# First attention of a four-layer block: two heads at a time, halves of the array for scores and values

### What is the reference?

```python
q = einsum('oc,bcn->bon', Wq, layernorm(x))       # 512 x 512
k, v = split(einsum('oc,bcm->bom', Wkv, context), 2, axis=1)
sim = einsum('bhdi,bhdj->bhij', q, k)             # 8 heads, 512 x 512 each
attn = softmax(sim, axis=-1)
out = einsum('bhij,bhdj->bhid', attn, v)
x = x + einsum('oc,bcn->bon', Wout, out) + bout
```

### What does the change do?

`attention(nc, 0, ...)` is replaced by a new function, `first_attention`. Two heads share 128 partitions, head 2u in rows 0 to 63 and head 2u+1 in rows 64 to 127, as the projection leaves them; so no stacking DMAs are there. A step is one chunk of 128 keys for two heads; a batch has 16 steps, all batches 256. In a step PE runs, for each half of the rows, four score matmuls (high x high, low x high, high x low, and `shift` x `row` for the maxima) and one rough-score matmul eight steps ahead. The probabilities stay fp32; the values are fp32 too, 64 columns a head, and the two heads write the two halves of `ps_o`. The sums are no longer a by-product: POOL adds up the probabilities over a head's four chunks, and every eight steps one group of fp32 matmuls with ones (`sum_up`) finishes them. They are inverted in a compact form through DRAM. Loops over batches are written out in full.

The core of the diff (in it `STEPS` is 16, `T` 256, `AHEAD` 8, `RING` 6, `ROWS` 3, `HG` 4, `TILES` 12; `HALVES` are the slices of rows 0 to 63 and 64 to 127):

```diff
-def attention(nc, layer, x_all, stats, mv, rstd, d):
+def first_attention(nc, x_all, stats, mv, rstd, d):
...
+            def place_maxima(v):
+                sp.wait_ge(maxrow, v + 1)
+                need(sp, scores, KD * (v - ROWS + 1))
+                for i in range(2):
+                    at = DH0 * i
+                    sp.dma_start(row[at:at + 1, v % ROWS, :], max_rows[KD * i:KD * i + KD, v % 2, :]).then_inc(rows_in, 16)
+
+            def compact_sums(g):
+                sp.wait_ge(sums_kept, g + 1)
+                need(sp, compact_in, 16 * g)
+                for hh in range(HG):
+                    at = P // HG * hh
+                    sp.dma_start(sums_d[hh:hh + 1, :], sums[at:at + 1, :]).then_inc(sums_out, 16)
+                sp.wait_ge(sums_out, 16 * HG * (g + 1))
+                need(sp, inverse_out, 16 * g)
+                sp.dma_start(compact[:, :], sums_d[:, :].rearrange("h (p n) -> (h p) n", n=N16)).then_inc(compact_in, 16)
+
+            def spread_inverse(g):
+                sp.wait_ge(recip, g + 1)
+                need(sp, inverse_in, 16 * HG * g)
+                sp.dma_start(inverse_d[:, :].rearrange("h (p n) -> (h p) n", n=N16), compact[:, :]).then_inc(inverse_out, 16)
+                sp.wait_ge(inverse_out, 16 * (g + 1))
+                need(sp, normalised, 2 * g)
+                for hh in range(HG):
+                    sp.dma_start(inverse[HALVES[hh % 2], hh // 2, :], inverse_d[hh:hh + 1, :].to_broadcast([DH0, D])).then_inc(inverse_in, 16)
+
             load_context(1)
+            place_maxima(0)
+            load_context(2)
+            for s in range(T):
+                g = s // 8 - 1
+                if s % KD == 2 and s // KD + 1 < KD * B:
+                    place_maxima(s // KD + 1)
+                if s % 8 == 4 and g >= 0:
+                    compact_sums(g)
...
+            def add_up(s):
+                v, j = s // KD, s % KD
+                if j == 0:
+                    return
+                pool.wait_ge(exped, s + 1)
+                total = added_up[:, v // 2 % 2, 2 * (v % 2):2 * (v % 2) + 2, :]
+                if j == 1:
+                    need(pool, summed, v // 2 - 1)
+                    first = probs[:, (s - 1) % RING, :, :]
+                else:
+                    pool.wait_ge(added, added_by(s - 1))
+                    first = total
+                pool.tensor_tensor(total, first, probs[:, s % RING, :, :], ALU.add).then_inc(added, 1)
+
...
+            def max_products(i):
+                n, u, t = i // STEPS, i % STEPS // KD, i % KD
+                need(pe, maxed, i)
+                if t == 0:
+                    pe.wait_ge(evac_high, 8 * n + 2 * u + 2)
+                for half, rows in enumerate(HALVES):
+                    last = nc.tensor.matmul(ps_max[:, half, :], qk_h[rows, n % 2, 2 * u, P * t:P * t + P], qk_h[rows, n % 2, 2 * u + 1, :],
+                                            start=True, stop=True)
+                last.then_inc(max_scores, 1)
+
...
+            def score_products(s):
+                n, u, j, v = s // STEPS, s % STEPS // KD, s % KD, s // KD
+                need(pe, exped, s)
+                if j == 0:
+                    pe.wait_ge(rows_in, 32 * (v + 1))
+                    pe.wait_ge(lows, 8 * n + 2 * u + 2)
+                q_h, q_l = qk_h[:, n % 2, 2 * u, :], qk_l[:, n % 2, 2 * u, :]
+                k_h, k_l = (a[:, n % 2, 2 * u + 1, P * j:P * j + P] for a in (qk_h, qk_l))
+                for m, (a, b) in enumerate(((k_h, q_h), (k_l, q_h), (k_h, q_l), (shift[:, :], row[:, v % ROWS, :]))):
+                    for half, rows in enumerate(HALVES):
+                        last = nc.tensor.matmul(ps_st[:, half, :], a[rows, :], b[rows, :], start=m == 0, stop=m == 3)
+                last.then_inc(scores, 1)
+
+            def weigh_values(s):
+                n, u, j, v = s // STEPS, s % STEPS // KD, s % KD, s // KD
+                pe.wait_ge(exped, s + 1)
+                if j == 0:
+                    need(pe, kept, v - 1)
+                    pe.wait_ge(v_out, KD * n + KD)
+                for half, rows in enumerate(HALVES):
+                    h = 2 * u + half
+                    last = nc.tensor.matmul(ps_o[rows, v % 2, :], values[:, n % 2, j, DH0 * h:DH0 * h + DH0], probs[:, s % RING, half, :],
+                                            start=j == 0, stop=j == KD - 1)
+                last.then_inc(weighted, 1)
+
+            def sum_up(g):
+                pe.wait_ge(added, 6 * g + 6)
+                pe.wait_ge(maxrow, min(2 * g + 4, KD * B))
+                need(pe, sums_kept, g)
+                for hh in range(HG):
+                    at = P // HG * hh
+                    last = nc.tensor.matmul(ps_tr[at:at + P // HG, :], ones[:, :], added_up[:, g % 2, hh, :], start=True, stop=True)
+                last.then_inc(summed, 1)
+
...
+            for s in range(T):
+                n, r = s // STEPS, s % STEPS
+                score_products(s)
+                if s + AHEAD < T:
+                    max_products(s + AHEAD)
+                if s % KD == 1 and s // KD + 1 < KD * B:
+                    transpose_maxima(s // KD + 1)
+                if s > 0:
+                    weigh_values(s - 1)
+                if r < TILES and n + 1 < B:
+                    if r > 0:
+                        tile_left(pe, n + 1, r - 1)
                     else:
+                        need(pe, residual, n - 1)
+                    project(n + 1, r, ps_misc[:, :])
+                if r >= TILES and n > 0:
+                    if r == TILES:
+                        if n + 1 < B:
+                            tile_left(pe, n + 1, TILES - 1)
+                        else:
+                            pe.wait_ge(residual, n - 1)
+                    project_out(n - 1, r - TILES)
+                if s % 8 == 3 and s > 8:
+                    sum_up(s // 8 - 1)
+            weigh_values(T - 1)
...
+            def exponential(s):
+                act.wait_ge(scores, s + 1)
+                if s >= RING:
+                    act.wait_ge(weighted, s - RING + 1)
+                    act.wait_ge(added, added_by(s - RING))
+                act.activation(probs[:, s % RING, :, :], ps_st[:, :, :], ACT.Exp).then_inc(exped, 1)
...
+            def maxima(i):
+                v = i // KD
+                dve.wait_ge(max_scores, i + 1)
+                if i % KD == 0:
+                    need(dve, tposed, v - 1)
+                dve.tensor_reduce(negmax[:, v % 2, :, i % KD], ps_max[:, :, :], AX.X, ALU.max, negate=True).then_inc(maxed, 1)
...
+            def invert(g):
+                dve.wait_ge(compact_in, 16 * (g + 1))
+                dve.reciprocal(compact[:, :], compact[:, :]).then_inc(recip, 1)
...
-        attention(nc, 0, x_all, stats, mv, rstd3, d)
+        first_attention(nc, x_all, stats, mv, rstd3, d)
```

More of the change, by code:

```diff
@@ L243, in over_batches @@
         turn((B - 2 + q, q))
-def attention(nc, layer, x_all, stats, mv, rstd, d):
[L255 to L268, removed]
+def first_attention(nc, x_all, stats, mv, rstd, d):
+    STEPS = 16
+    T = STEPS * B
+    AHEAD = 8
+    RING = 6
+    ROWS = 3
+    HG = 4
+    GROUPS = 2 * B
+    TILES = 12
+    FIRST = 6
+    N16 = HG * D // P
+    HALVES = (slice(0, DH0), slice(DH0, P))
@@ L360, in tile_left, with added_by @@
         def tile_left(eng, n, t):
[L362 to L385, removed]
+            need(eng, lows, 8 * n + min(t + 1, 8))
+            need(eng, v_out, KD * n + max(t - 7, 0))
+        def added_by(s):
+            return 3 * (s // KD) + max(1, s % KD)
         @block.sync
@@ L692, in take_out @@
-            def take_out(n, h):
-                if not L0 and h % 2 != 1:
-                    return
-                u = h if L0 else h // 2
-                half = slice(64 * (u % 2), 64 * (u % 2) + 64)
-                slot = (u // 2) % 2
-                need(act, weighted, KD * (H * n + h) + KD)
-                need(act, pair_done, PAIRS * n + u // 2 - 1)
-                act.activation(sums[half, slot, :], ps_o[64:128, u % 2, :], ACT.Copy)
-                act.activation(plain[half, slot, :], ps_o[0:64, u % 2, :], ACT.Copy).then_inc(o_out, 1)
@@ new lines, in _ @@
+            input_highs(1)
+            for s in range(T):
+                n, r = s // STEPS, s % STEPS
+                exponential(s)
+                if s % 8 == 4 and s > 8:
+                    keep_sums(s // 8 - 1)
+                if s % KD == 1 and s > KD:
+                    take_out(s // KD - 1)
+                if r < TILES and n + 1 < B:
+                    evacuate(n + 1, r, ps_misc[:, :])
+                if r == 13 and n + 2 < B:
+                    input_highs(n + 2)
+            take_out(KD * B - 1)
@@ new lines, in _ @@
+            for t in range(8):
+                low(0, t, first_bank(t))
+            norm(1)
+            for i in range(AHEAD):
+                maxima(i)
+                if i == KD - 1:
+                    keep_rows(0)
+            for s in range(T):
```

(13 more changed lines are left out.)

561 lines of the change are left out of this document (127 added, 434 removed).

### What did one profiled run look like?

The page is one execution under the profiler, slowest core; times in us unless marked ns, Lnnn a source line. Parts: engine busy times, 40 slices in busy tenths (PEclk is TensorE's granted clock), DMA queues, the critical chain, the costliest instruction groups (busy, mean ns, idle before and its releaser), DMA issues. The chain is left out here.

```text
span 2740.8 us, 37682 instructions
## 1 busy us (share of the span) xinstructions
PE 2109.5 (77%) x10966; PEld 911.8 (33%) x10966; DVE 1942.6 (71%) x2956; ACT 1534.1 (56%) x2567; POOL 1453.4 (53%) x1205
## 2 busy tenths in 40 slices
PE   2999999999999930699984888888884206999980
PEld 0444444444444410244431222222223103555540
DVE  5888888888888858767655777777753734666656
ACT  2988889888888821545432566666654003444430
POOL 1777777777777720366633222222203475777760
PEclk8999999999999975899997899999995658999995
DMA  4333222323223142600002222222211005666647
GB/s 135 62 62 63 61 54 50 73 53 70 54 50 65 28 181 73 192 1 1 1 1 59 36 56 59 57 56 56 56 28 69 1 1 179 196 190 204 200 140 307
DMA packets 197765, 224.73 MB, mean 82 GB/s; under 512 B 41675, under 2 KB 163019, under 8 KB 194425
## 3 DMA queue, kind: packets, MB, share of 16 engines
q1 hardware_dynamic: 174496, 184.01, 27.0%
q0 software_dynamic: 17408, 33.67, 3.8%
q10 hardware_dynamic: 5720, 5.45, 0.6%
HBM read 129.94 MB, written 59.41 MB: 69 GB/s over the span
## 5 line engine op out<-in xcount | busy, mean ns | idle before, releaser
L455 POOL TENSOR_TENSOR a_p_l<-a_probs,a_p_h 128x512 f16<-128x512 f32 x512 | 588.1, 1157 | 236.9 <-ACT a_p_h L690 228.3
L1275 DVE TENSOR_REDUCE a_negmax<-a_ps_max 128x1 f32<-128x512 f32 x512 | 333.2, 684 | 118.8 <-PE a_ps_max L1123 115.1
L1222 ACT ACTIVATE a_probs<-a_ps_st 128x512 f32<-128x512 f32 x512 | 288.9, 595 | 196.4 <-PE a_ps_st L1144 193.8
L754 DVE TENSOR_REDUCE a_negmax<-a_ps_max 128x1 f32<-128x512 f32 x512 | 339.8, 684 | 45.9 <-PE a_ps_max L559 41.1
L684 ACT ACTIVATE a_probs<-a_ps_st 128x512 f32<-128x512 f32 x512 | 293.9, 592 | 92.6 <-PE a_ps_st L43 76.9
L690 ACT ACTIVATE a_p_h<-a_probs 128x512 f16<-128x512 f32 x512 | 320.3, 626 | 0.8
L789 DVE RECIPROCAL a_sums<-a_sums 128x128 f32<-128x128 f32 x256 | 236.2, 936 | 9.9 <-ACT a_plain L702 9.9
L559 PE MATMUL a_ps_max<-a_k_hh,a_q_hl 128*128 128x512 f16 x512 | 196.5, 385 | 36.6 <-DMA a_k_lo<-a_qk_l 35.6
L1123 PE MATMUL a_ps_max<-a_k_st,a_q_st 96*128 96x512 f16 x512 | 201.8, 395 | 9.8 <-DVE a_negmax L1275 6.2
L1144 PE MATMUL a_ps_st<-a_q_st,a_k_st 97*128 97x512 f16 x512 | 196.8, 387 | 8.0 <-ACT a_probs L1222 2.5
L43 PE MATMUL a_ps_st<-a_q_hl,a_k_hh 128*128 128x512 f16 x512 | 194.9, 381 | 10.0 <-ACT a_probs L684 9.9
(11 more groups left out here) (408 smaller groups left out, 4631.5 us busy)
## 6 DMA issues: line engine op xcount, KB each, us to landing
s_raw<-in_guT SPq DMA_DIRECT2D x32, 768.0 KB, 5.6
a_k_hh<-a_qk_h SPq DMA_DIRECT2D x64, 256.0 KB, 5.0
m_y_tok<-f_nothing SPq DMA_DIRECT2D x16, 1024.0 KB, 10.3
c_yg<-m_y_tok SPq DMA_DIRECT2D x16, 1024.0 KB, 9.0
a_ctx_in<-in_ctx SPq DMA_DIRECT2D x32, 256.0 KB, 2.7
a_q_hl<-a_qk_h SPq DMA_DIRECT2D x32, 256.0 KB, 4.4
a_q_hm<-a_qk_h SPq DMA_DIRECT2D x32, 256.0 KB, 5.0
a_q_hl<-a_qk_l SPq DMA_DIRECT2D x32, 256.0 KB, 5.0
```

Of the source, the lines that this page charges most:

```text
L455: pool.tensor_tensor(p_l[:, h % 2, j, :], probs[:, h % RAWS, j, :], p_h[:, h % 2, j, :], ALU.subtract).then_inc(p_split, 1)
L754: dve.tensor_reduce(negmax[:, h % 2, t:t + 1], ps_max[:, t % 2, :], AX.X, ALU.max, negate=True).then_inc(maxed, 1)
L1222: act.activation(probs[:, s // HG % 3, s % HG, :], ps_st[:, s % 2, :], ACT.Exp, scale=DH1 ** -0.5).then_inc(exped, 1)
L1275: dve.tensor_reduce(negmax[:, g % 2, at:at + 1], ps_max[:, i % 2, :], AX.X, ALU.max, negate=True).then_inc(maxed, 1)
```

### How long did it take before?

| | us |
|---|---|
| median of 3 runs | 2748.59 (2745.42 to 2748.62) |
| the profiled execution | 2742.61 |
| its span, first to last instruction | 2740.8 |
| first attention, from the first projection matmul to the last residual | 32.7 to 991.9 of the span |
| of these, PE's main loop, from the first score matmul | from 63.9 |

### What did the forecast say?

PE (TensorE) was taken as the bound. Start 54, loop 798 and end 18 give 870 us instead of 991.9, 122 less; with 20 for waits, -102: 2640 profiled, 2647 us median. Range 2576 to 2775.

### What happened to the run time?

The kernel now needs 4.1% less time.

The changed kernel takes 2634.28 us (median; 2634.05 to 2635.58), the kernel before, run beside it, 2747.02 us: a ratio of 0.959 [0.957, 0.961].

What follows compares the result with a forecast made beforehand.

Steps and rivals of the forecast that it cites:

- Scores and rough scores: Ten 64-row matmuls a step on PE, in five pairs, each pair running at once: 5 x 0.215 = 1.08 us.
- the lower bound: Score pairs on PE: 0.215 us a pair if both run at once, against 0.43 one after the other.
- rival 1: Score pairs on PE: the row halves run one after the other, 275 us, time 2922; chance 0.09.
- rival 2: Score pairs run together, but the next pair's weight load isn't hidden: 0.10 us a pair, 128 us, time 2775; chance 0.09.
- Values: Two fp32 matmuls of 64 columns a step in the column halves: 0.10 to get in plus 1.00, so 1.10 us.
- The barest step: PE step with only scores, rough scores and values: 1.08 + 1.10 = 2.18 us.
- The other terms: PE additions in some steps: projection 0.745 us (180), output matmul 0.98 (60), transpose 0.21 (63), `sum_up` 1.10 (31).
- The allowance for waits: Unseen PE waits in the loop: half of the earlier 4.8% share, 2.5% of 798, 20 us.
- the 6 us from the profiled execution to the median: Whole kernel: the median of the runs was taken to stand 6 us above the profiled execution.
- Start and end: First attention's ends: first score at 54 us instead of 63.91, and 18 us after the loop.
- Other engines: 1024 columns take DVE 1.22, ACT 1.03, POOL 2.35 us; none was expected to set the usual 2.92 us step.
- Rival 3: Row of maxima comes 1 us late every four steps because SP waits for the sums: 64 us, time 2711; chance 0.08.

Runs made afterwards that it cites:

- same_half: Changed kernel with scores and rough scores of both heads read from the same 64 rows, PSUM banks unchanged: 2919.98 us.
- half_adds: Changed kernel with POOL adding up only the first head of each pair, half the elements of each addition: 2631.89 us.
- column_both: Changed kernel with the projection's f16 matmuls and the output projection's fp32 matmul both made in two column halves: 2599.24 us.
- by_head: Changed kernel with the four score matmuls of the upper rows issued first, then the four of the lower rows: 2636.04 us.

### Why was the prediction right?

**Scores and rough scores** (forecast 1.08 us for five pairs): 1.19 from the first pair to the values, of which 0.10 is the change of form that the forecast had put with the values. The choice of the lower bound was an inference from the column quarters, with no row of two row halves at work; it came out, and same_half shows that the other bound, rival 1, was real. The next pair 0.215 us later is also the answer to rival 2: the load is hidden.

**Values** (1.10 with the changes on both sides): 1.01, and the 0.10 ahead of them. The barest step comes to 2.20 for 2.18.

**The other terms**: projection 0.75 (0.745), transpose 0.20 (0.21), output matmul 1.06 (0.98: the late second load was not in the sum), `sum_up` 1.00 from its start to the next (1.10: mostly it follows a projection, and the change between them takes the place of the one that the projection's 0.75 holds already, so that the forecast had one too many). With the measured sizes the loop sums to 256 x 2.20 + 180 x 0.75 + 63 x 0.20 + 60 x 1.06 + 31 x 1.00 = 805 us, and the loop takes 805.0. Nothing else is in it.

**The allowance for waits** is the term that was mis-sized: 20 us, and PE idles 0.23 us in 794. It was half the share of idle time that the kernel before has, carried over to a kernel in which DVE and ACT have about half the work. The argument had no row of its own; the busy times that the prediction had worked out for the other engines, 1.8 us of a step's 2.92 on DVE and ACT and 2.2 on POOL, spoke for a smaller one. Without it the forecast would have been 2627, 7 us below the result instead of 13 above. That it would have come so near is partly luck. Against the forecast the loop took 7 us more, the start 2.5 less and the end 1 more; the later stages took 8 more in these executions; and the 6 us from the profiled execution to the median were not there (2634.14 and 2634.28 us).

**Start and end**: the first score came at 51.5 us for 54; the projection was done at 37.8 (38.9), and the eight rounds of rough scores with their transpose took 13.7 us (15). The end took 18.9 for 18, with its parts off both ways: 1.6 us until ACT takes the sums (2.6), 10.6 to the normalisation (9.0), 2.5 for it (2.5) and 4.1 for the last output matmul and the residual (3.5).

**Other engines**: DVE 1.219 us for 1.22, ACT 1.024 for 1.03, POOL 2.352 for 2.35. half_adds shows POOL covered. Rival 3 would have shown as PE waiting for the rows' DMAs, and PE idles for 0.23 us in the whole loop; the usual step takes 2.95 us (2.92).

**Where the gain comes from**, by starts: a step is 2.20 us for 2.58, 97 us in 256 steps (rough scores 0.215 less, values 0.28 less, one change more in front of the values). The changes of form around projections (180 x 0.105 = 19 us) and the dearer output matmuls (60 x 0.20 = 12), with `sum_up` (31), take 62 of it back, and the transposes, 63 of 0.20 for 128 of 0.11, bring 1: some 37 us net of work.

The rest of the loop's 108 us, some 70, are nearly all waits that are gone. In the loop before, 135 matmuls start more than 0.05 us later than the distance of their kind allows (0.215, 0.43 for a record of an fp32 matmul, 0.11 for a transpose), together 67 us: 24 in front of the rough scores, 19 in front of the transposes, 15 in front of the scores, 8 in front of projections and output matmuls. The busy times show only 46 of them as idle, because a matmul's record outlasts the start of its successor by 0.16 us and hides as much of a wait. The idle part is named by the view of waits (engine, tile, line <- releaser: us in total, times, longest):

```profile
PE a_ps_max L559 <- DMA a_k_lo<-a_qk_l: 21.5, 15, 1.9
...
PE a_ps_st L43 <- ACT a_probs L684: 9.9, 16, 1.3
...
PE a_ps_tr L565 <- DVE a_negmax L754: 5.5, 18, 0.8
```

Nearly half of the idle 46 us, 21.5 us in 15 waits, one a batch, was the wait for the stacking DMAs, which the change takes out. The prediction's sum held all of this, since it went from PE's old end to PE's new work. Its text put the waits at 2.7 us a batch, from a window of 56 us; a batch takes 57.9 (the output matmuls at 199.9 and 836.4 us are eleven batches apart), so that by starts over 4 are waits, and it did not look for what they were. So the loop's gain came less from TensorE's work, which the prediction priced step by step, than from its no longer waiting.

### What carries over to other kernels?

Price every change of the array's form between neighbouring matmuls: 0.10 us each here, with 0.05 to 0.10 more where an fp32 matmul stands behind it. Putting work into the form of its neighbour (column_both) gave 35 us, a third of what the whole rewrite had given. Row halves and column halves of the array did two small matmuls in the time of one here, so stacking operands to fill the rows wasn't needed for it. Waits are read from the distances of matmul starts, since the idle time of the busy view showed only two thirds of them. An allowance for unseen waits should be worked out from the slack of the other engines after the change, not from the idle share before it.

### What did the runs show that was not expected?

Two matmuls in different row halves start together even when three others of the same half stand between them in the program: by_head, 2636.04 us for 2634.28, pairs at 501.49, 501.72, 501.93 and 502.15. And behind a change of form an fp32 matmul is dearer inside as well: its second record comes 0.10 us late with 128 weight columns and 0.05 with 64, so that putting the output matmul into column halves saved 0.20 us a step where 0.10 was expected.
